# Expert weights prepared beside the attention: by pairs in three uniform blocks, issued by the sync engine, with three query buffers and unrolled heads

### What is the reference?

```python
# attention, layer 0: x (2, 1024, 512), 16 heads of 32
q, k, v = [einsum('btc,hcd->bhtd', layernorm(x), W) + b for W, b in ...]
probs = softmax(einsum('bhtd,bhsd->bhts', q, k) * 32 ** -0.5 + causal)
x = x + einsum('bhts,bhsd->bhtd', probs, v).transpose(...) @ Wo + bo
# experts: gate and up (32, 192, 512), down (32, 512, 192)
g, u = einsum('th,eih->tei', y, w_gate), einsum('th,eih->tei', y, w_up)
x = x + einsum('tei,ehi->th', silu(g) * u * masked_w[:, :, None], w_down)
```

### What does the change do?

The host lays the weights of two experts out as three blocks of 128 x 1536: gate and up of the one, of the other, and down of both. In the third block the last 64 rows of the two experts' down weights stand one under the other, each once. GpSimd splits each block with one copy and one subtraction, 1536 elements wide. It issues no transfers; the sync engine issues them in one program order with the loads of queries and keys. The queries have three buffers, and an output is stored by halves, with a semaphore for each. The loops of heads are unrolled on TensorE, ScalarE, VectorE and the sync engine. `Wo` is loaded into the buffer of the raw blocks after the last of them.

```diff
-        q_st, k_st = [... for b in range(E)], [... for b in range(E)]
+        q_st, k_st = [... for b in range(Q_BUFS)], [... for b in range(E)]     # Q_BUFS = 3
-        raw_gu, raw_dn = [sb(f"e_raw_gu{x}", [P, GU]) for x in range(2)], [sb(f"e_raw_dn{x}", [P, DN]) for x in range(2)]
-        gu_parts, dn_parts = [sb(f"e_gu_parts{x}", [P, 2 * GU], F32R) for x in range(2)], sb("e_dn_parts", [P, 3 * D], F32R)
+        raw_all, parts_all = sb("e_raw", [P, UNITS_OF_PAIR, UNIT_W]), sb("e_parts", [P, UNITS_OF_PAIR, 2, UNIT_W], F32R)
+        raw_wo = raw_all[:, :, :].rearrange("p x c -> p (x c)")[:, :KD * D].rearrange("p (k d) -> p k d", k=KD)
...
         # gpsimd
-            def split_gate_up(it, e, x, final):
-                ...
-            def split_down(it, e, x, final):
-                ...
+            def split_high(u, x, first):
+                pool.wait_ge(w_loaded[x], u * 16 + 16)
+                if not first:
+                    pool.wait_ge(w_stored[x], u * STORES[x] * 16)
+                nc.gpsimd.tensor_copy(high[x], raw[x]).then_inc(high_done, 1)
+            def split_low(u, x):
+                pool.wait_ge(high_done, u * UNITS_OF_PAIR + x + 1)
+                nc.gpsimd.tensor_tensor(low[x], raw[x], high[x].bitcast(F32), ALU.subtract).then_inc(low_done, 1)
+            def split_pair(u, first):
+                split_high(u, 0, first)
+                split_high(u, 1, first)
+                split_low(u, 0)
+                split_low(u, 1)
+                split_high(u, 2, first)
+                split_low(u, 2)
...
         # sync engine
+            def store_gate_up(u, x):
+                sp.wait_ge(low_done, u * UNITS_OF_PAIR + x + 1)
+                sp.dma_start(w_split[2 * u + x, :, :2 * W_GU], ...).then_inc(w_stored[x], 16)
+            def store_down(u):
+                sp.wait_ge(low_done, u * UNITS_OF_PAIR + 3)
+                ... # four transfers: two of the main rows, two of the rest
+            for u in range(HEADS):
+                more = u + 1 < HEADS
+                for x in range(2):
+                    store_gate_up(u, x)
+                    if more:
+                        load_raw(u + 1, x)
+                if u + E < HEADS:
+                    sp.wait_ge(cols_done, u * PER_UNIT + 8 * BATCH)
+                    load_k(u + E, 0)
+                store_y(u, 0)
+                store_down(u)
+                if more:
+                    load_raw(u + 1, 2)
+                else:
+                    sp.dma_start(raw_wo, wo.rearrange("(k p) d -> p k d", p=P)).then_inc(wo_loaded, 16)
+                if u + E < HEADS:
+                    sp.wait_ge(cols_done, (u + 1) * PER_UNIT)
+                    load_k(u + E, 1)
+                store_y(u, 1)
+                if u + Q_BUFS < HEADS:
+                    for half in range(2):
+                        load_q(u + Q_BUFS, half)
...
         # tensor (scalar and vector alike)
-            body(0, True, False)
-            with pe.Fori(1, BODIES - 1) as it:
-                body(it, False, False)
-            body(BODIES - 1, False, True)
+            for it in range(BODIES):
+                body(it, it == 0, it == BODIES - 1)
...
         # vector, evacuate
-                if half == 0:
-                    dve.wait_ge(y_stored, (u + 1) * 64)
+                dve.wait_ge(y_stored[half], (u + 1) * 64)
```

More of the change, by code:

```diff
@@ L505, in attend @@
     RING = 4
+    Q_BUFS = 3
+    STORES = (1, 1, 4)
     BUFS = 3
@@ L509, in attend @@
     K_QK = 3 * DH
-    GU, DN = W_GU, W_RAW - W_GU
     FROM_POOL = 11 + E
@@ L515, in attend @@
         sb = lambda n, s, dt=F32: ctx.enter_context(nc.sbuf_tensor(n, s, dt))
-        q_st, k_st = [sb(f"q_st{b}", [P, BATCH, T], F32R) for b in range(E)], [sb(f"k_st{b}", [P, BATCH, T], F32R) for b in range(E)]
+        q_st, k_st = [sb(f"q_st{b}", [P, BATCH, T], F32R) for b in range(Q_BUFS)], [sb(f"k_st{b}", [P, BATCH, T], F32R) for b in range(E)]
         v_pair = [sb(f"v_pair{b}", [P, TILES, VW]) for b in range(E)]
         probs = [[sb(f"probs{a}{b}", [P, HALF]) for b in range(RING)] for a in range(BATCH)]
-        y_st, raw_wo = sb("y_st", [P, T]), sb("raw_wo", [P, KD, D])
+        y_st = sb("y_st", [P, T])
         neg_max, second = sb("neg_max", [P, BATCH, TB]), sb("second_max", [P, BATCH, HB])
@@ L524, in attend @@
         warm = sb("exp_warm", [P, 1])
-        raw_gu, raw_dn = [sb(f"e_raw_gu{x}", [P, GU]) for x in range(2)], [sb(f"e_raw_dn{x}", [P, DN]) for x in range(2)]
-        gu_parts, dn_parts = [sb(f"e_gu_parts{x}", [P, 2 * GU], F32R) for x in range(2)], sb("e_dn_parts", [P, 3 * D], F32R)
+        raw_all, parts_all = sb("e_raw", [P, UNITS_OF_PAIR, UNIT_W]), sb("e_parts", [P, UNITS_OF_PAIR, 2, UNIT_W], F32R)
+        raw, high, low = [[t(x) for x in range(UNITS_OF_PAIR)] for t in (lambda x: raw_all[:, x, :], lambda x: parts_all[:, x, 0, :], lambda x: parts_all[:, x, 1, :])]
+        raw_wo = raw_all[:, :, :].rearrange("p x c -> p (x c)")[:, :KD * D].rearrange("p (k d) -> p k d", k=KD)
         pb = lambda n, w: ctx.enter_context(nc.psum_tensor(n, [P, w], F32))
@@ L530, in attend @@
         sem = semaphores(ctx, nc)
-        low_loaded, q_up_loaded, k_up_loaded = [[sem(f"{n}_loaded{b}") for b in range(E)] for n in ("qk_low", "q_up", "k_up")]
-        consts, rows_done, max_done, joined, parts_done, turned, shift_ready, cols_done, exp_done, v_ready, pv_done, y_done, y_stored, turns_begun, loads_begun, warmed = [
+        q_low_loaded, q_up_loaded = [[sem(f"{n}_loaded{b}") for b in range(Q_BUFS)] for n in ("q_low", "q_up")]
+        k_low_loaded, k_up_loaded = [[sem(f"{n}_loaded{b}") for b in range(E)] for n in ("k_low", "k_up")]
+        consts, rows_done, max_done, joined, parts_done, turned, shift_ready, cols_done, exp_done, v_ready, pv_done, y_done, turns_begun, warmed = [
             sem(n) for n in ("att_consts", "rows_done", "max_done", "max_joined", "max_parts_done", "max_turned", "shift_ready", "cols_done", "exp_done", "v_ready",
[L534 to L537, removed]
+                             "pv_done", "y_done", "v_turns_begun", "exp_warmed")]
+        y_stored = [sem(f"y_stored{half}") for half in range(2)]
+        w_loaded, w_stored = [[sem(f"e_{n}{x}") for x in range(UNITS_OF_PAIR)] for n in ("loaded", "stored")]
+        high_done, low_done = sem("e_high_done"), sem("e_low_done")
         wo_loaded, wo_split = sem("wo_loaded"), sem("wo_split")
@@ L549, in _ @@
                 pool.memset(v_pair[b][:, :, DH:], 1.0).then_inc(consts, 1)
-            pool.memset(raw_gu[0][:, :T], 0.0).then_inc(consts, 1)
-            pool.memset(raw_gu[1][:, :T], 1.0).then_inc(consts, 1)
+            pool.memset(raw[0][:, :T], 0.0).then_inc(consts, 1)
+            pool.memset(raw[1][:, :T], 1.0).then_inc(consts, 1)
             pool.wait_ge(consts, 6 + E)
@@ L554, in _ @@
                                base=K_QK + 1, pattern=[[0, T]], channel_multiplier=-1).then_inc(consts, 1)
-            pool.affine_select(out=raw_gu[1][:, :T], in_=raw_gu[1][:, :T], compare_op=ALU.is_ge, fill=0.0,
+            pool.affine_select(out=raw[1][:, :T], in_=raw[1][:, :T], compare_op=ALU.is_ge, fill=0.0,
                                base=-K_QK - 2, pattern=[[0, T]], channel_multiplier=1).then_inc(consts, 1)
@@ L563, in _, with take_v @@
             pool.wait_ge(consts, CONSTS)
[L564 to L574, removed]
+            def take_v(u, h, first):
+                if not first:
@@ L575, in take_v @@
                     pool.wait_ge(pv_done, (u - 1) * PER_UNIT + BATCH * RING)
                     pool.sem_inc(turns_begun, 1)
-                nc.gpsimd.tensor_copy(v_pair[e][:, :, :DH], v_rows[:, :, bass.ds(u * DH, DH)]).then_inc(v_ready, 1)
-            def split_gate_up(it, e, x, final):
[L580 to L583, removed]
+                nc.gpsimd.tensor_copy(v_pair[h][:, :, :DH], v_rows[:, :, bass.ds(u * DH, DH)]).then_inc(v_ready, 1)
@@ L584, in split_gate_up @@
+            def split_high(u, x, first):
+                pool.wait_ge(w_loaded[x], u * 16 + 16)
                 pool.sem_inc(turns_begun, 1)
-                if not start(it, e):
-                    pool.wait_ge(gu_stored[x], u * 16)
+                if not first:
+                    pool.wait_ge(w_stored[x], u * STORES[x] * 16)
                     pool.sem_inc(turns_begun, 1)
-                nc.gpsimd.tensor_copy(hi, raw_gu[x][:, :]).then_inc(gu_split, 1)
-                pool.wait_ge(gu_split, p * 2 + 1)
+                nc.gpsimd.tensor_copy(high[x], raw[x]).then_inc(high_done, 1)
@@ L595, in split_gate_up @@
-                if not final:
-                    load_gu(p + 2, x)
-            def split_down(it, e, x, final):
[L599 to L634, removed]
+                nc.gpsimd.tensor_tensor(low[x], raw[x], high[x].bitcast(F32), ALU.subtract).then_inc(low_done, 1)
@@ new lines, in split_pair @@
+            def split_pair(u, first):
[5 more added lines that the diff above has]
+                split_low(u, 2)
```

(128 more changed lines are left out.)

### Where does the old version spend its time?

One profiled execution on the slowest core, in us unless ns is written; L12 is line 12 of the kernel. 1 busy time (PEld: TensorE's weight loads), 2 busy tenths in 40 slices (PEclk: granted clock), 3 DMA queues, 4 the chain that ended last, 5 costly groups with the idle time before them and its releaser, 6 DMA issues. The chain is left out here.

```text
span 2574.1 us, 47582 instructions
## 1 busy us (share of the span) xinstructions
PE 2334.5 (91%) x12710; PEld 1773.7 (69%) x12712; DVE 1497.5 (58%) x3155; ACT 977.3 (38%) x2202; POOL 1094.5 (43%) x993
## 2 busy tenths in 40 slices
PE   7969998996756999999999779999989998999998
PEld 5855455443535989989989648888855664788886
DVE  6336556663566555555555457999256665655554
ACT  3114555453254444444444342222255553312221
POOL 3128888776002666666667501111166663000000
PEclk9978999998866999999999879999999999999999
DMA  5458999996355999999999834447499761000001
GB/s 178 122 175 311 346 338 329 341 326 252 116 204 145 245 283 281 258 265 273 271 263 221 149 129 148 168 163 232 141 217 225 166 151 38 13 25 25 25 9 66
DMA packets 263307, 491.18 MB, mean 191 GB/s; under 512 B 31889, under 2 KB 149137, under 8 KB 253458
## 3 DMA queue, kind: packets, MB, share of 16 engines
q1 hardware_dynamic: 197202, 272.17, 34.9%
q0 software_dynamic: 62976, 212.42, 29.4%
q10 hardware_dynamic: 3024, 5.29, 0.6%
HBM read 592.96 MB, written 198.79 MB: 308 GB/s over the span
## 5 line engine op out<-in xcount | busy, mean ns | idle before, releaser
L1431 PE MATMUL m_ps_u<-m_ring,m_xT_hi 128*128 x1280 | 370.4, 350 | 0.2 <-issue 0.2
L1399 POOL DMA_INDIRECT expert_sum<-x_res,token_of x160 | 257.1, 1607 | 182.9 <-DMA expert_sum<-x_res,token_of 66.3
L808 ACT ACTIVATE probs<-ps_c 128x512 f32<-128x512 f32 (+3 forms) x384 | 179.1, 491 | 208.7 <-PE ps_c L741 102.7
L1431 PEld LDWEIGHTS m_ps_u<-m_ring,m_xT_hi 128*128 128x128 f32 x1280 | 236.7, 190 | 1.2 <-issue 0.6
L1431 PE MATMUL m_ps_u<-m_ring,m_xT_lo 128*128 x640 | 216.9, 339 | 0.0
L1392 POOL DMA_INDIRECT m_xg<-x_rows,token_of x160 | 172.5, 1078 | 100.6 <-issue 92.3
L709 PE MATMUL ps_r<-k_st,q_st 96*128 96x512 f32 (+3 forms) x384 | 163.8, 433 | 53.4 <-DVE neg_max L838 22.4
L1878 PE MATMUL s_ps<-s_x_hi,s_w_hi 128*128 128x512 f32 x512 | 199.7, 390 | 1.6 <-POOL s_w_lo L1848 1.6
L1878 PE MATMUL s_ps<-s_x_lo,s_w_hi 128*128 128x512 f32 x512 | 199.3, 389 | 0.0
L1878 PE MATMUL s_ps<-s_x_hi,s_w_lo 128*128 128x512 f32 x512 | 199.2, 389 | 0.0
L2647 DVE TENSOR_TENSOR x_res<-f_ps_o,x_res 128x512 f32<-128x512 f32 x176 | 109.3, 684 | 143.4 <-PE f_ps_o L2540 143.4
(11 more groups left out here) (357 smaller groups left out, 5782.0 us busy)
## 6 DMA issues: line engine op xcount, KB each, us to landing
m_ring<-w_split SPq DMA_DIRECT2D x160, 1536.0 KB
m_ring<-w_split SPq DMA_DIRECT2D x160, 768.0 KB
w_split<-e_gu_parts POOLq DMA_DIRECT2D x32, 1536.0 KB
proj<-s_out SPq DMA_DIRECT2D x32, 1024.0 KB, 4.0
e_raw_gu<-w_experts POOLq DMA_DIRECT2D x32, 768.0 KB
w_split<-e_dn_parts POOLq DMA_DIRECT2D x32, 768.0 KB
e_raw_dn<-w_experts POOLq DMA_DIRECT2D x32, 512.0 KB
q_st<-q_parts SPq DMA_DIRECT2D x32, 256.0 KB
```

The source lines that it names most:

```text
L808: nc.scalar.activation(probs[a][j % RING][:, :width], ps_c[(j * BATCH + a) % BUFS][:, :width], ACT.Exp, scale=SCALE).then_inc(exp_done, 1)
L1399: pool.indirect_dma_start(acc[j % 2], rows_at(j), y[j % TURNS], None, bounds_check=PADDED - 1, oob_is_err=True, compute_op=ALU.add).then_i ...
L1431: last = nc.tensor.matmul(ps_u[b % 2][:, :W_UP], x[b % 2][:, k, :], ring[:, first + k * GU_ROW:][:, bass.ds(place, W_UP)], start=(n == 0), ...
```

### How fast was the old version?

| | |
|---|---|
| median of 3 runs | 2579.88 us (2578.06 to 2584.63) |
| profiled execution, its own time | 2575.64 us |
| its span | 2574.1 us |
| PE busy over the span | 2334.5 us (91%) |
| DVE / ACT / POOL busy | 1497.5 / 977.3 / 1094.5 us |
| GpSimd's DMA queue (software_dynamic) | 212.42 MB, 29.4% of 16 engines' span |
| sync engine's DMA queue (hardware_dynamic, q1) | 272.17 MB, 34.9% |

### Did it help?

The edit cost 3.6% of the run time.

The changed kernel takes 2673.8 us (median; 2665.58 to 2679.07) against 2580.57 us of the kernel before: ratio 1.0357, 95% interval 1.0331 to 1.0384. It is 93 us slower.

The account below looks back on a forecast made before the run. TensorE (46.0 of 50 us) and the DMA engines (0.96 busy) bound the heads. 17 us of TensorE waits, capped by 12 us of transfers, were counted as 10 us: 2570 us, 8 times in 10 between 2548 and 2600.

Parts of the forecast that it names:

- storing the last rows once saves 12 us at 340 GB/s: Heads' transfers: without the second copy of each expert's last 64 down rows, 4.2 MB less moves, 12 us at 340 GB/s.
- GpSimd's saved issues and its "narrower" operations are worth nothing: Heads: GpSimd, busy 41 us of 50, keeps no engine waiting, so fewer issues and narrower operations gain nothing by themselves.
- the third query buffer takes the waits for queries away: Heads, TensorE's score matmuls by rows: queries asked for almost a head earlier remove 6.9 us, 10 us over all heads.
- the halves of the output the waits of VectorE: Heads: storing by halves frees VectorE's 12.2 us wait, cutting a third of TensorE's 15.4 us, 7 us over all heads.
- the keys stand behind blocks of weights with a narrow slack: Heads, one queue: keys follow weight blocks, with narrow slack from column eight to the next head; no size given.
- The rival: Heads: one in-order queue moves 283 GB/s instead of 340, adding 84 us less 12, about 2650 us; slower: 0.23.
- the terms counted as 17 us: Heads, TensorE's idle time: 10 us from waits for queries and 7 us from waits for VectorE's maxima.

### Why was the prediction wrong?

It forecast 2570 us, within 2548 to 2600; measured were 2673.8.

The main cause is the shape of the two transfers that store the last 64 down rows of a pair. With a leading size of 2 (the two experts are the first dimension of the destination), issued by the sync engine, they run on two of the 16 DMA engines: in the trace the DMA share falls to about 0.13 once in every head, and in one such stretch of 6 us the rate was 47 GB/s. At that rate their 524 KB take 11 us. They are enough for the whole loss: with GpSimd's subtractions cut into pieces of 512 columns the kernel takes 2674.0 us with these two transfers, and 2574.4 with four transfers of 64 rows in their place. The unrolled heads, the third query buffer and the single queue all stand in the kernel of 2574.4 us too, so the loss is not theirs.

What sets the length of a head is then most likely the load of these two engines. No window of 2 us between 226 and 688 us of the changed kernel has a DMA share under 0.12, so two engines never rest, and an estimate from the trace gives their time: each moves a sixteenth of the other 7.9 MB of a head and half of the 0.52 MB, 0.75 MB in all, which takes 30 us at 25 GB/s (most 2 us windows of the troughs show 51 GB/s for the two); a head took 30.2 us. With the same two transfers issued by ScalarE, on a queue apart from the loads, the kernel took 2683.4 us; that fits the load of the two engines better than the order in one queue, though GpSimd there waited 192.7 us for these stores.

Beside the heads they lengthened the way to the output projection, since the load of `Wo` stands behind them (49.0 us, and 26.2 once they were four), and the experts (664.4 us, and 646.7 once they were four), for which no mechanism was found. The Trainium skill, page "DMA: Bandwidth & Descriptors", section "Why a DMA increments its semaphore by 16 and not by 1", has the rule: the engines used are the largest number up to 16 that divides the slowest dimension, not counting sizes of 1, of both sides. Here the destination gives 2, and the trace agrees: 13.2% of 16 engines is 2.1 engines. The same section excepts some transfers that GpSimd issues, and the kernel before with this shape on GpSimd's queue showed no lasting trough.

Point by point:

- That storing the last rows once saves 12 us at 340 GB/s: this step failed. The two queues did move 4.2 MB less over the whole kernel. But the step took every byte to move at the rate of the stretch before and looked at the bytes, not at the shapes of the transfers that the change adds. The two transfers, 524 KB of 8.4 MB per head (278 GB/s over 484 us, 16 heads), moved at 47 GB/s.
- That GpSimd's saved issues and its "narrower" operations are worth nothing because no engine waits for GpSimd: wrong as well, hidden until the first cost was gone. The operations are not narrower: gate and up keep their 1536 columns, now with two subtractions back to back, and the down weights went from 512 columns to 1536. The list of waits does not name this contention; it shows as the duration of the victim. VectorE's cast on eight columns took 790 ns on average in the kernel before, against 175 ns undisturbed, which could have been read there. With the transfers repaired and GpSimd's subtractions still 1536 wide and back to back, the kernel took 2634.1 us; with the subtractions cut into 512, 2574.4. So GpSimd's long subtractions cost 60 us once the transfers are right. The Trainium skill, page "SBUF — State Buffer", section "Who interferes with whom", says that VectorE's casts contend with GpSimd where they run in a two-port mode, that its operations with two SBUF inputs contend with a GpSimd operation that reads SBUF, and that the second to issue waits for the whole of the first. The trace agrees: VectorE's operations end with GpSimd's to within 0.1 us. Whether the cast runs in a two-port mode, no run shows.
- That the third query buffer takes the waits for queries away, and the halves of the output the waits of VectorE: both waits left the lists. 9.6 us of TensorE's waits for queries went to none, and VectorE's 19.9 us for the stored output to a single wait of 11.4 us in the changed kernel and to none once the transfers were repaired. With both costs out, TensorE still waited 26 us before the rows, where it had waited 32: the terms counted as 17 us were worth 6 us of waits.
- That the keys stand behind blocks of weights with a narrow slack: named, but given no price. In the changed kernel TensorE waited 67.6 us before the first rows of a head, about 5 us per wait (that it waits for the keys there is inferred); once the transfers were repaired the wait was 1.4 us, and 13.5 us with the subtractions cut as well.
- The rival, that one in-order queue fills the engines only to 283 GB/s, 2650 us: near in number, wrong in mechanism. The changed kernel did run its heads at 278 GB/s, but as a mean of 367 and 65, and the repaired one moves 315 to 349 GB/s through the same single queue.

What a wait costs is more than itself. In the heads TensorE's idle time grew by 40 us, and the same matmuls took 17 us longer at a lower granted clock, 0.86 for 0.93; around a wait of 6 us of the changed kernel that ended at 449 us, the clock stood at 0.50 (1.2 GHz) from 446 to 462 us.

Without its two costs the change gives 2574.4 us against 2577.6, interval 0.9947 to 1.0009: no gain that these runs establish.

### What carries over to other kernels?

Price a transfer by its shape as well as its bytes: a leading size of 2 from the sync engine put 6% of the bytes of a head on an eighth of the engines and cost 100 us (40 while GpSimd's long subtractions hid the rest). Before putting wide operations of GpSimd back to back, look at VectorE's shortest operations with operands in SBUF: their mean duration, not the list of waits, tells whether they already wait for GpSimd; here subtractions in pieces of 512 columns instead of 1536 gave 60 us back at 0.6 us more work for two blocks. Repair one cost, and read the trace anew before the cause is called found: here the stage kept its length to the microsecond while the reason changed.

### What did the runs show of the hardware that was not expected?

The issue of a transfer can itself take long: the sync engine's issues, about 0.6 us each, took up to 9.24 us for one in the heads while the two-engine transfers were being worked off.

The experts, 200 us later, were slower as well in each of the three kernels that sent the two-engine transfers from the sync engine or ScalarE: there TensorE waited 13.8, 15.9 and 12.2 us for expert weights, and not at all in the other four (one profiled execution of each). In the changed kernel this wait is (800 to 1580 us):

```profile
PE m_ps_u L1420 <- DMA m_ring<-w_split: 13.8, 5, 3.8
```

These transfers had landed before the output projection began. Why the experts are slower after them was not tested.
